# Copies ahead of a root, masks by affine selects, and all heads packed for the output product, in a fused attention and FP4 block

## The edit

Three things and the scheduler's numbers. The copies of the first transposed tiles get a priority ahead of the second root of the layer norm's variances. The cut of later keys moves from VectorE to GpSimd, as an affine select without a table. The heads of the later two head groups are packed by DMA into 128 rows, too (where the first two were already), except the last block's; the output product then uses one piece of `woT` for two head groups.

```diff
-FIRST = {"cut": 0.087, ..., "take": 1.855, "xq": 1.486, "gu": 2.959, ..., "exp": 1.126, "mul": 20.553, ("rest", "k"): 21.104, ..., "shrink": 3.578}
+FIRST = {"cut": 2.502, ..., "take": 4.67, "xq": 1.058, "gu": 1.179, ..., "exp": 5.082, "mul": 5.282, ("rest", "k"): 1.398, ..., "shrink": 12.913}
-PACE = (0, 0.37, 0.408, 0.97)
+PACE = (0.087, 0.128, 0.541, 0.955)
-LEAD = 0.57
+LEAD = 0.586
...
-        add("x_in", ("x_in", g), "in", 3500.0 if g else 6500.0)
-    add("w_in", ("w_in",), "w_in", 10000.0)
+        add("x_in", ("x_in", g), "in", (5400.0, 8400.0, 4800.0, 600.0)[g])
+    add("cs_in", ("cs_in",), "cs_in", 16500.0)
+    add("w_in", ("w_in",), "w_in", 10700.0)
...
-            add("take_x", ("take", "x", g, u), "act", 520.0, ("x", g, u), first=0.2, frees=("x", g, u))
+            add("take_x", ("take", "x", g, u), "act", 520.0, ("x", g, u), first=0.05, frees=("x", g, u))
...
-                    add("cut", ("cut", b, n, pair, off), "dve", 680.0, *deps, first=FIRST["cut"])
+                add("cut", ("cut", b, n, pair, off), "pool", 680.0, *deps, first=FIRST["cut"])
...
             def pack_att(b):
                 hg, qb = BLOCKS[b]
+                late = hg >= PACKED
                 sp.wait_ge(att_ready, scale_att_no["scale_att", b] + 1)
+                if late:
+                    sp.wait_ge(att_packed[qb], PACKED * HG * 16)
                 for h in range(HG):
-                    first = (hg * HG + h) * HEAD
-                    sp.dma_start(packed_att[qb][first:first + HEAD, :], att_of(b)[h * VW:h * VW + HEAD, :]
-                                 ).then_inc(att_packed[qb], 16)
+                    first = (hg % PACKED * HG + h) * HEAD
+                    sp.dma_start(packed_rows(late, qb)[first:first + HEAD, :], att_of(b)[h * VW:h * VW + HEAD, :]
+                                 ).then_inc((late_packed if late else att_packed)[qb], 16)
...
-                hgs = [BLOCKS[b][0]] if part else [0] + [hg for hg in range(PACKED, HGS) if hg != BLOCKS[b][0]]
-                for hg in hgs:
-                    rows = packed_att[qb] if hg < PACKED else att[:, hg * QB + qb, :]
-                    mm = nc.tensor.matmul(job_bank(job)[:, 0:DIM], rows[:, t % QT * P:(t % QT + 1) * P],
-                                          woT[:, max(0, hg - PACKED + 1), :], start=(hg == hgs[0]), stop=(hg == hgs[-1]))
+                if part:
+                    pieces = [(packed_rows(True, qb), 1, P) if b < LAST else (att_of(b), 2, P)]
+                else:
+                    pieces = [(packed_rows(False, qb), 0, P)] + [(packed_rows(True, qb), 1, HG * HEAD)] * (b == LAST)
+                for n, (rows, piece, k) in enumerate(pieces):
+                    mm = nc.tensor.matmul(job_bank(job)[:, 0:DIM], rows[0:k, t % QT * P:(t % QT + 1) * P],
+                                          woT[0:k, piece, :], start=(n == 0), stop=(n == len(pieces) - 1))
...
+            def cut_later_keys(step):
+                first = step * HG % PROB_SLOTS
+                own = prob[:, first:first + HG, 0, 0:P]
+                pool.wait_ge(probs_ready, (step + 1) * HG)
+                nc.gpsimd.affine_select(own, own, [[0, HG], [1, P]], ALU.is_ge, zero, base=0, channel_multiplier=-1
+                                        ).then_inc(cut_ready, 1)
...
-                    own, limits = cut_later_keys(dve, *name[1:])
-                    nc.vector.tensor_tensor(own, own, limits, ALU.min).then_inc(cut_dve, 1)
```

More of the change, by code:

```diff
@@ L46 @@
 PACKED = P // (HG * HEAD)
-WO_PARTS = 1 + HGS - PACKED
+WO_PARTS = 3
 PARTS = 3
@@ L63 @@
 MASK = -3.0e38
-KEEP = 3.0e38
 GATE_ROWS = GU // P
@@ L131 @@
 SHRINK_KINDS = ("h", "down", "x")
[L134 to L139, removed]
+FIRST = {"cut": 2.502, ("scale", "gate"): 2.321, ("scale", "x"): 3.116, ("scale", "down"): 1.399,
+         ("scale", "h"): 1.711, "mag": 14.643, "round": 3.798, "norm": 12.744, "weights": 1.311, "take": 4.67,
+         "xq": 1.058, "gu": 1.179, "silu": 1.906, "hid": 0.179, "h": 1.966, "down": 8.938, "add": 1.237,
+         "tile": 2.752, "reduce": 0.371, "score": 2.49, "load": 6.062, "x": 2.287, "kq": 0.231, "v": 4.402,
+         "turn": 0.529, "exp": 5.082, "weigh": 5.021, "proj": (3.284, 3.029), "mul": 5.282, "cast": 1.92,
+         ("rest", "k"): 1.398, ("rest", "q"): 1.65, "shrink": 12.913}
 WEIGHT = 100
-PACE = (0, 0.37, 0.408, 0.97)
+PACE = (0.087, 0.128, 0.541, 0.955)
 CUT_FROM = 2
-CUT_ON_POOL = ()
-LEAD = 0.57
+LEAD = 0.586
 DOWN_AFTER = 0
@@ L266, in make_plan @@
         for name, w in (("k", GROUP), ("q", OG)):
-            deps = [("kq", g)] + ([("rest", name, g - 2, 1)] if g >= 2 else [])
+            deps = [("kq", g)] + ([("rest", name, g - 2, 1)] if g >= 2 else [("cs_in",)])
             add("turn", (f"turn_{name}", g), "dve", dve_ns(2 * w, 2) + dve_ns(w, 2) + 100, *deps, first=FIRST["turn"])
@@ L398, in make_plan @@
             if cut_later(b, pair):
-                if b in CUT_ON_POOL:
-                    add("cut", ("cut", b, n, pair, off), "pool", 1450.0, *deps, first=FIRST["cut"])
-                else:
-                    add("cut", ("cut", b, n, pair, off), "dve", 680.0, *deps, first=FIRST["cut"])
+                add("cut", ("cut", b, n, pair, off), "pool", 680.0, *deps, first=FIRST["cut"])
                 deps = [("cut", b, n, pair, off)]
@@ L413, in make_plan @@
             add("scale_att", ("scale_att", b), "pool", 1300.0, ("spread", b))
-            if hg < PACKED:
-                add("pack", ("pack", b), "sp", HG * 500.0, ("scale_att", b), lag=4000.0, first=1.5)
+            behind = [("pack", a) for a in range(b) if hg >= PACKED and BLOCKS[a][1] == qb and BLOCKS[a][0] < PACKED]
+            add("pack", ("pack", b), "sp", HG * 500.0, ("scale_att", b), *behind, lag=4000.0, first=1.5)
         else:
@@ L432, in make_plan @@
             if part:
-                deps = [("scale_att", b) if b < LAST else ("scale_last", t % QT), ("add_proj", t, 0)]
+                deps = [("pack", b) if b < LAST else ("scale_last", t % QT), ("add_proj", t, 0)]
             else:
-                deps = [("pack" if BLOCKS[a][0] < PACKED else "scale_att", a) for a in range(b) if BLOCKS[a][1] == t // QT]
+                deps = [("pack", a) for a in range(b) if BLOCKS[a][1] == t // QT and (b == LAST or BLOCKS[a][0] < PACKED)]
                 deps.append(("add_down", t))
-            add(f"proj{part}", ("proj", t, part), "pe", (1 if part else WO_PARTS - 1) * DIM * four, *deps, first=FIRST["proj"][part])
+            add(f"proj{part}", ("proj", t, part), "pe", (1 if part or b < LAST else 2) * DIM * four, *deps,
+                first=FIRST["proj"][part])
             add(f"add_proj{part}", ("add_proj", t, part), "dve", dve_ns(DIM), ("proj", t, part), first=0.2, frees=("proj", t, part))
@@ L492, in program @@
         numbered, ("score", "weigh", "top", "recip", "scale_att", "silu"))
[L493 to L496, removed]
+    cut_steps = {name[1:]: n for n, name in enumerate(name for name in plan if name[0] == "cut")}
     last_score_of = {name[1]: n for name, n in score_no.items()}
@@ L546, in program @@
         futureb = sb("futureb", [P, P], BF16)
-        keep = sb("keep_sb", [P, P])
         def key_slot(arena):
@@ L607, in ln_tiles, with packed_rows @@
             return slice(gs[0] * GT, (gs[-1] + 1) * GT)
+        def packed_rows(late, qb):
+            return att[:, qb, :] if late else packed_att[qb]
         def att_of(b):
@@ L650, in program @@
         score_full, probs_ready, weighed = sem("score_full"), sem("probs_ready"), sem("weighed")
-        keep_loaded, cut_pool, cut_dve = sem("keep_loaded"), sem("cut_pool"), sem("cut_dve")
+        cut_ready = sem("cut_ready")
         acc_taken = sem("acc_taken")
@@ L658, in program @@
         att_ready = sem("att_ready")
-        att_packed = sems("att_packed", QB)
+        att_packed, late_packed = sems("att_packed", QB), sems("late_packed", QB)
         y_stored = sem("y_stored")
@@ L721, in program @@
         acc = banks[:, SHARE * SCORE_SLOTS, :]
[L723 to L731, removed]
         def extra_rows(hg, keys, cols):
@@ L806, in _ @@
             sp.dma_start(future, d["future"]).then_inc(future_loaded, 16)
-            sp.dma_start(keep[:], d["keep"]).then_inc(keep_loaded, 16)
             sp.dma_start(wd_raw, d["w_down"].rearrange("(r p) i -> p r i", p=P)).then_inc(down_loaded, 16)
@@ L1052, in weigh @@
                 if cut_later(b, pair):
-                    pe.wait_ge(cut_pool if b in CUT_ON_POOL else cut_dve, cut_steps[b, at, pair, off] + 1)
+                    pe.wait_ge(cut_ready, cut_steps[b, at, pair, off] + 1)
                 else:
@@ L1075, in project @@
                     pe.wait_ge(att_packed[qb], PACKED * HG * 16)
-                    pe.wait_ge(att_ready, max(scale_att_no["scale_att", a] for a in range(b) if BLOCKS[a][1] == qb) + 1)
+                    if b == LAST:
+                        pe.wait_ge(late_packed[qb], HG * 16)
                 elif b < LAST:
```

(29 more changed lines are left out.)

## What the kernel has to compute

```python
scores = jnp.einsum('bhqd,bhkd->bhqk', rope(q), rope(k)) / sqrt(16)
scores = jnp.where(causal, scores, finfo.min)
out = jnp.einsum('bhqk,bhkd->bhqd', softmax(scores), v)      # then @ Wo.T
...
gate, y = fp4_linear(xn, w_gate), fp4_linear(xn, w_up)
ffn = fp4_linear(silu(gate) * y, w_down)
...
return x + attention(xn) + ffn
```

## Where the time went without the edit

| | before |
|---|---|
| median of 3 executions | 412.23 us (412.06 to 415.1) |
| profiled execution | 411.37 us |
| its span, slowest core (core 2) | 409.6 us (cores 404.9 to 409.6) |
| TensorE matmul busy | 364.5 us (89%) |
| VectorE busy | 324.2 us (79%) |
| ScalarE busy | 227.1 us (55%) |
| GpSimd busy | 103.8 us (25%) |
| granted TensorE clock, mean of core 2 | 0.954 |

### Its profile

How to read it: one execution, slowest core, us unless ns; L and a number is a source line. 1 busy time by engine, 2 the same in 40 slices (tenths; PEclk the granted TensorE clock), 3 DMA queues, 4 the chain that set the end, 5 groups by cost and what they waited for, 6 DMA issues and landing times.

```text
span 409.6 us, 6368 instructions; the slowest of 8 cores (404.9 to 409.6 us)
## 1 busy us (share of the span) xinstructions
PE 364.5 (89%) x2236; PEld 194.6 (48%) x2236; DVE 324.2 (79%) x595; ACT 227.1 (55%) x338; POOL 103.8 (25%) x112
## 2 busy tenths in 40 slices
PE   0698967679997998999999999999999999999797
PEld 0365644154662332353466663433343445667576
DVE  3599999989899978999987989999999900224855
ACT  3356633029461066667585787585565877575610
POOL 5036784241431001130012641001000032001710
PEclk9999998559999589999999999999999999999999
DMA  7965996847006402000334101000000010000002
GB/s 191 273 178 167 165 239 181 148 79 118 2 0 117 79 15 52 22 18 18 68 61 105 38 2 26 4 3 27 14 0 4 2 47 8 2 2 5 34 15 78
DMA packets 20627, 26.72 MB, mean 65 GB/s; under 512 B 4145, under 2 KB 16321, under 8 KB 20021
## 3 DMA queue, kind: packets, MB, share of 16 engines
q1 hardware_dynamic: 19718, 21.22, 21.9%
q10 hardware_dynamic: 815, 5.03, 6.5%
q0 software_dynamic: 64, 0.06, 0.2%
HBM read 19.87 MB, written 5.89 MB: 63 GB/s over the span
## 4 chain that ended last, share of the span: by engine, by line
PE 56%; DVE 14%; ACT 4%; DMA 3%; issue 2%; POOL 2%; DVEq 0%; ACTq 0%
PE banks L1061 13%; PE banks L1042 12%; PE banks L1009 11%; DVE top L1487 8%; PE banks L973 8%; PE banks L993 4%; ACT early L1228 3%; PE banks L1085 2%; DMA early<-recips 2%; DVE hid L1421 2%; DVE hid L1420 1%; PE banks L1015 1%; PE banks L989 1%; PE banks L967 1%; DMA recips<-compact 1%
## 5 line engine op out<-in xcount | busy, mean ns | idle before, releaser
L1228 ACT ACTIVATE early<-banks 128x1024 f32<-128x1024 f32 (+3 forms) x192 | 144.8, 815 | 82.0 <-PE banks L1042 81.1
L1487 DVE TENSOR_REDUCE top<-banks 128x1 f32<-128x512 f32 (+1 forms) x288 | 178.7, 682 | 9.0 <-PE banks L1009 6.4
L1009 PE MATMUL banks<-slot 104*128 104x512 bf16 (+1 forms) x240 | 81.4, 391 | 10.8 <-DVE top L1487 8.8
L1061 PE MATMUL banks<-early,vs 128*32 128x512 f32 (+3 forms) x768 | 71.9, 492 | 0.3 <-DVE early L1564 0.3
L1042 PE MATMUL banks<-slot 107*128 107x512 bf16 (+3 forms) x288 | 69.4, 332 | 1.0 <-ACT early L1228 0.4
L1009 PEld LDWEIGHTS banks<-slot 104*128 104x128 bf16 x240 | 21.6, 99 | 59.6 <-issue 53.7
L973 PE MATMUL banks<-wguT,xqT 128*128 128x256 f32 (+1 forms) x192 | 39.2, 362 | 0.1
L1042 PEld LDWEIGHTS banks<-slot 107*128 107x128 bf16 x288 | 24.3, 98 | 28.6 <-ACT early L1228 16.0
L973 PEld LDWEIGHTS banks<-wguT,xqT 128*128 128x128 f32 x192 | 34.7, 190 | 4.4 <-ACT xqT L1181 0.4
L1061 PEld LDWEIGHTS banks<-early,vs 128*32 128x32 f32 x768 | 19.7, 109 | 33.5 <-issue 29.0
L1564 DVE TENSOR_TENSOR early<-early,keep_sb 128x512 f32<-128x512 f32 x24 | 17.7, 736 | 16.3 <-ACT early L1228 15.9
(11 more groups left out here) (131 smaller groups left out, 465.8 us busy)
## 6 DMA issues: line engine op xcount, KB each, us to landing
early<-recips SPq DMA_DIRECT2D x7, 256.0 KB
k_parts<-early SPq DMA_DIRECT2D x6, 256.0 KB, 5.9
k_parts<-hT SPq DMA_DIRECT2D x6, 256.0 KB, 7.8
slot<-k_parts ACTq DMA_DIRECT2D x2, 768.0 KB, 8.0
slot<-in_w_gu SPq DMA_DIRECT2D x1, 1408.0 KB, 14.4
x_own<-in_x_own SPq DMA_DIRECT2D x4, 256.0 KB, 8.6
late<-in_x_oth SPq DMA_DIRECT2D x4, 256.0 KB, 9.7
early<-in_cos SPq DMA_DIRECT2D x4, 256.0 KB, 6.7
```

The costliest lines, as they stand in the source:

```text
L1009: mm = nc.tensor.matmul(bank[:, h * keys:(h + 1) * keys], qs[s][0:MASK_ROWS, h0 + h, j * P:(j + 1) * P], ks[s][0:MASK_ROWS, h0 + h, first: ...
L1061: mm = nc.tensor.matmul(acc[h * VW:(h + 1) * VW, off:GROUP], vs_all[:, v:v + VW], prob[:, (step * HG + h) % PROB_SLOTS, side, 0:GROUP - of ...
L1228: nc.scalar.activation(prob[:, n % PROB_SLOTS, :, 0:width], score_slot(n)[:, :, 0:width], ACT.Exp, scale=HEAD ** -0.5).then_inc(probs_read ...
L1487: nc.vector.tensor_reduce(top[:, j % QT, h0:h0 + heads, c:c + 1], job_bank(job)[:, 0:heads * keys].rearrange("p (h c) -> p h c", h=heads), ...
```

## Timing with the edit

The kernel now needs 1.3% more time.

The kernel became slower: a median of 420.74 us over 20 executions against 413.06 us over 20 of the kernel before, a ratio of 1.0132 with a 95% interval of 1.0107 to 1.0157.

A forecast was written before the change was run, and what follows sets the result against it. It took TensorE as the limit in the middle, with VectorE nearly full from 20 to 180 us. Gains 1.5 + 1 + 1.7 = 4.2 us, taken as 5.5 with reordering, gave 406.7 us, range 399 to 414.

The forecast's parts named there:

- The start: First projection: copies ahead of the second root let it start some 2.5 us earlier, of which 1.5 us counted as gain.
- The masks: Chain of waits near the end: moving a 1.79 us mask from VectorE to GpSimd gains 1 us; elsewhere nearly all hidden.
- Four output products fewer: Last output products: packing all head groups needs 20 products for 24, at 0.43 us each, 1.7 us less.
- The new scheduling numbers reorder everything between: Between start and end: TensorE's slack from 50 to 92 us leaves a little, raising the gain from 4.2 to 5.5 us.
- The other side named: GpSimd: masks behind 1.34 us products hold the weighing; eight of 24 cost 10.7 us, about 418 us; slower by over 1%: 0.17.

## Looking back

### Why the prediction was wrong

The main cause of the loss is the new order of the steps that the new scheduling numbers make, and not the three mechanisms. With the new order of the steps up to the first score tile alone (the earlier copies are part of it), all else as before, the kernel took 418.83 us, 1.2% more than before (interval 0.7 to 1.6%), against 1.3% for the whole change. With all three mechanisms in the old order the cores whose clock was not lowered took 409.3 us in the median, against 408.0 of before on the same chip and 413.6 of the changed kernel. Masks on GpSimd alone gave a ratio of 1.003 and earlier copies alone 0.996, both with 1 inside the interval; the packing was not run by itself.

How much the order behind the start adds stays open. With the old start put back into the changed kernel, 0.4% was left by the time of the slowest core (0.1 to 0.7%), but the cores with an unlowered clock still took 412.3 us in the median, 4.3 more than before.

The mechanism of the start, from the traces: the new order puts VectorE's first key rotation ahead of the statistics of the last two row groups. VectorE runs its steps in the given order, so on core 3 it waits 1.9 us for the projection that the rotation needs, with statistics behind it whose input had landed for the third row group. The Trainium skill says in *PSUM — Partial Sum Buffer*, section "Engine vs sequencer instructions", that VectorE's queue is strictly first in, first out; the trace agrees, with those 1.9 us idle. The statistics, done later, meet GpSimd's products, and three of their small passes take 2.06, 1.27 and 1.08 us instead of 0.17. Together VectorE is 5.6 us behind at 33 us and 4.1 at 42 us, and it has little room to catch up: from 30 to 60 us it is busy 8.7 to 9.9 of every 10. The transposes of the third and fourth row groups begin at 36.2 and 48.7 us instead of 29.6 and 37.9; TensorE is busy 5.6 of 10 us from 30 to 40 and falls to 1.2 GHz from 38.7 to 45.5. That the wait and the long passes make up most of the start's cost is read from rows. With the new start alone, VectorE's busy time up to the first tile grew by 5.3 us for as many instructions, and that tile came 7.1 us later. The runs tested the start order as a whole; putting the statistics back ahead of the rotation in the changed kernel moved the ratio to 1.008, too little to be sure by itself.

Point by point:

- The start, 1.5 us of gain, because the first copies come ahead of the second root. The effect was real: in the mean of the eight cores the first projection started at 13.6 us instead of 15.7 and ended 1.8 us earlier. Alone it was not resolved from none, with a ratio of 0.996 and a median 0.8 us higher. In the full change it bought nothing: what waited on it was the rotation, and the order made VectorE wait there.
- The masks, 1 us of gain near the end. Not seen. With them alone the time was 0.3% higher, not resolved from none, and the chain of waits at the end holds 1.87 us of masks on GpSimd and two GpSimd products of 2.0 us, where 1.79 us of a mask on VectorE stood before. Those 1.79 us were one mask, 0.74 us in the mean, that began while a GpSimd product of 2.01 us ran; after, one mask took 1.28 us in the chain, against 0.66 in the mean. The price was overestimated (662 ns, against 1,337 ns taken from a product of two inputs), but a cheaper mask does not help where the wait is for the exponentials.
- Four output products fewer, 1.7 us. The count fell as said: 48 records of the output product became 40, 13.5 us became 12.3 on core 3. But the stretch of them that the end waits for grew from 7.9 us for 36 records to 8.6 for 32, so this step failed too: it priced the new products like the old. A tile of the last block still takes three products, one of them now with 64 rows, and takes 1.68 us instead of 1.30, with weight loads idle 0.33 us on either side of that product. The 8.6 us stand on every core of every kernel run with the packing, in the old order too, and the 7.9 us on every core of the kernel before. Ahead of that stretch 0.6 us were won, so the time from the last exponential to the end stayed at 20 us. That the 64 rows are the reason is read from rows; no run changes them alone.
- "The new scheduling numbers reorder everything between; TensorE's slices of six and seven tenths between 50 and 92 us leave a little to win." This is the step that failed most. It took 1.3 us as a gain from a part of the change that was not costed, and the sign was wrong: the new start alone cost 1.2%, and the order behind it may cost more, whose size stays open. The slices of six and seven tenths were no free room: VectorE was at eight or nine tenths beside them. Where the changed kernel has such a hole, behind its first block, letting gate and up products in earlier took it from 1.3% to 2.9% over before: the hole moved on with VectorE's tiles.
- The other side named was masks that hold the weighing on GpSimd, at 418 us. The time was nearly right and the cause was not, so that is luck: masks alone did not cost that, GpSimd idled 80.8 us ahead of its 24 masks, waiting for the exponentials, and TensorE stood idle only 0.7 us in all for a mask (both on core 3).

### What to carry to other kernels

A list scheduler's numbers are part of the kernel: when a diff moves them, compare the two orders engine by engine at the start, and price the first step on which a full engine now waits with ready work behind it, before pricing the mechanisms. To tell an order from a mechanism, splice the finished order (one kernel's first steps, the other's rest) and do not exchange the numbers, which makes a third order. A step that becomes ready sooner gains nothing if the engine behind it is full. Fewer products are not less time if the new ones have another shape: the last stretch of output products grew from 7.9 to 8.6 us with two products fewer.

### What the runs showed of the hardware

A VectorE pass with two inputs in SBUF can wait out a whole GpSimd product, even when it is as small as 128x8. The 128x8 addition took 2.06 us at 25.52 beside a GpSimd product from 25.43 to 27.55, and 0.17 us where GpSimd was idle; the 128x768 pass took 2.77 us at 53.82 beside GpSimd's products from 53.64 on, and 0.96 us at 84.19. The Trainium skill says in *SBUF — State Buffer*, section "Who interferes with whom", that a VectorE instruction with two SBUF inputs contends with a GpSimd instruction that reads SBUF, that the shared port pair is an exclusive lock, and that issue order decides which one blocks; these rows agree, the long pass ending 0.03 us after GpSimd's product in the first case. The reductions of the score tiles, with one input in PSUM, kept 681 ns in the mean after and 682 before.

An affine select of 128x512 on GpSimd took 662 ns in the mean in both orders, against 1,274 ns for a product of that shape.

Three output products of 128 rows took TensorE 1.30 us a tile. With one of them at 64 rows they took 1.68 us, the weight loads idle 0.33 us on either side of it, on every core of six kernels.
